# A relation projection in four row groups of TensorE, with two smaller moves between engines

**Trace summary.** How to read it: one execution, slowest core, us unless ns; L and a number is a source line. 1 busy time by engine, 2 the same in 40 slices (tenths; PEclk the granted TensorE clock), 3 DMA queues, 4 the chain that set the end, 5 groups by cost and what they waited for, 6 DMA issues and landing times. The chain is left out here.

```text
span 4854.7 us, 73948 instructions
## 1 busy us (share of the span) xinstructions
PE 2496.2 (51%) x11271; PEld 1750.0 (36%) x11272; DVE 2097.6 (43%) x5434; ACT 1406.9 (29%) x4627; POOL 2387.3 (49%) x2428
## 2 busy tenths in 40 slices
PE   5202646666512364665668255556355557255556
PEld 2102534444401253444443133334233335133334
DVE  7403974444501496444468133335133335133335
ACT  3102746666501364666667000001000003000002
POOL 6773026565375402555535655553555551655551
PEclk9556977777755697777789566667566668566667
DMA  4443433333243343433338322222222221322221
GB/s 131 121 110 90 128 102 100 104 105 88 60 123 100 113 127 101 125 98 101 92 85 267 89 78 82 78 82 69 84 79 83 78 82 37 86 81 79 79 82 36
DMA packets 347323, 465.58 MB, mean 96 GB/s; under 512 B 112217, under 2 KB 262972, under 8 KB 343812
## 3 DMA queue, kind: packets, MB, share of 16 engines
q0 software_dynamic: 111808, 284.19, 20.4%
q1 hardware_dynamic: 161972, 111.43, 8.1%
q10 hardware_dynamic: 73236, 67.28, 4.9%
HBM read 385.51 MB, written 76.97 MB: 95 GB/s over the span
## 5 line engine op out<-in xcount | busy, mean ns | idle before, releaser
L374 PE MATMUL t_ps<-t_ring,shared 128*128 x2640 | 1034.3, 557 | 988.1 <-ACTq L218 651.7
L179 POOL DMA_INDIRECT ring<-feat_d,srcC x784 | 757.3, 966 | 1051.7 <-ACTq L239 816.1
L374 PEld LDWEIGHTS t_ps<-t_ring,shared 128*128 128x128 f32 x2640 | 690.1, 279 | 1332.7 <-issue 1213.1
L179 POOL DMA_INDIRECT t_ring<-feat_d,srcC x756 | 723.4, 957 | 576.8 <-ACTq L213 321.2
L246 ACT ACTIVATE ring<-ring,exC 128x64 f32<-128x64 f32 x3136 | 818.0, 336 | 129.4 <-issue 128.1
L299 DVE TENSOR_TENSOR acc<-acc,t_ps 128x256 f32 x440 | 185.5, 422 | 895.5 <-PE t_ps L374 573.6
L374 PE MATMUL bank<-ring,arena 128*128 x1408 | 522.8, 507 | 74.0 <-ACT ring L246 27.1
L969 PE MATMUL wide<-arena 128*128 128x100 bf16 x4704 | 275.9, 216 | 465.7 <-issue 226.8
L179 POOL DMA_INDIRECT t_ring<-rel_d,relC x378 | 357.7, 946 | 317.3 <-ACTq L213 163.4
L568 POOL DMA_INDIRECT attr_d<-abuf,attr_pos x392 | 406.5, 1037 | 176.1 <-issue 119.1
L283 DVE TENSOR_SCALAR shared<-lane,dlocT,weightT 128x128 f32<-128x128 f32 x1320 | 400.5, 356 | 56.0 <-issue 45.6
(11 more groups left out here) (307 smaller groups left out, 2571.8 us busy)
## 6 DMA issues: line engine op xcount, KB each, us to landing
arena<-lo_d ACTq DMA_DIRECT2D x392, 128.0 KB
t_ring<-feat_d SPq DMA_DIRECT2D x1664, 1.0 KB
t_ring<-feat_d ACTq DMA_DIRECT2D x1664, 1.0 KB
rel_d<-mid_stage SPq DMA_DIRECT2D x25, 1024.0 KB
arena<-attr_d SPq DMA_DIRECT2D x98, 260.0 KB
abuf<-in_attr SPq DMA_DIRECT2D x56, 448.0 KB
t_ring<-rel_d SPq DMA_DIRECT2D x832, 1.0 KB
t_ring<-rel_d ACTq DMA_DIRECT2D x832, 1.0 KB
```

The lines of the kernel that those rows point to most:

```text
L179: pool.indirect_dma_start(out=ring[:, u % RING, j, 0:D], out_offset=None, in_=table, in_offset=bass.IndirectOffsetOnAxis(ap=index[:, u, j: ...
L374: last = pe.matmul(ps[k % NHOT][:, 0:g.width], hot[:, k % NHOT, j, :], ring[:, slot, j, 0:g.width], start=(j == 0), stop=(j == 1))
```

**Timings so far.**

| what | value |
|---|---|
| median of 3 runs | 4855.52 us (4851.53 to 4856.21) |
| profiled execution, its time and its span | 4857.3 us, 4854.7 us |
| granted TensorE clock, mean | 0.712 |
| busy over the span: PE, DVE, ACT, POOL | 51%, 43%, 29%, 49% |
| 2590 to 2610 us: PE, DVE, ACT busy | 18.77, 18.24, 16.99 us of 20; clock 1.00, DMA share 1.03, 285 GB/s |
| 2630 to 2650 us: PE, DVE, ACT busy | 19.91, 15.77, 18.80 us of 20; clock 1.00, DMA share 0.64, 263 GB/s |
| middle stage, last eviction starts | 2659.50 us |
| first instruction of the next stage | 2665.11 us |
| second stage, products of neighbouring tiles start | 3355.26 and 3356.34 us |

**Reference program.**

```python
# layer 3: 8 relations, 8 blocks of 32 x 32 each
msg = h[edge_src] * edge_norm[:, None]
agg = segment_sum(msg, edge_rel * N + edge_dst, R * N).reshape(R, N, 8, 32)
out = einsum('rnbi,rbio->nbo', agg, weight.reshape(R, 8, 32, 32))
# layer 4, first half: x is the layer-normed, rectified node matrix
h = relu(x @ w1 + b1)
```

**Change tried.** The zeros of `blocks` are no longer stored. A 32-row slice of `ht` meets a 32-row slice of the weights, 256 columns wide (eight relations times 32 outputs): eight such products per tile, in four row groups of the array, two for each PSUM bank. All of a tile's products now follow the transposes of the next tile. The bank's order of columns differs, so the eviction writes runs of 32 elements. From tile nine on VectorE evicts bank 3, and ScalarE the other three. GpSimd no longer clears `blocks`. In the second stage ScalarE does all rectifications and all copies of transposed tiles.

```diff
-            blocks = sb("mid_blocks", [P, KD, RELS, P], scope=scope)
+            blocks = sb("mid_blocks", [P, KD, RELS, SUB], scope=scope)
...
+            def related(n, b):
+                return stage[:, n % NST, :, :].rearrange("p r (c b o) -> p c r b o", c=KD, b=4)[:, :, :, b, :]
...
-                        sp.dma_start(blocks[here:here + SUB, b // 4, :, here:here + SUB], w[b])\
+                        sp.dma_start(blocks[here:here + SUB, b // 4, :, :], w[b])\
...
-                    pool.memset(blocks[:, :, :, :], 0.0).then_inc(s_zero, 1)
...
                     def relate(pe, n, c):
-                        for g in range(2):
-                            if n:
-                                pe.wait_ge(s_rc, 4 * (n - 1) + 2 * c + g + 1)
-                            pe.matmul(p_rel[2 * c + g][:, :], ht[:, n % 2, c * P:(c + 1) * P],
-                                      blocks[:, c, 4 * g:4 * g + 4, :], start=True, stop=True).then_inc(s_rel, 1)
+                        for b in range(4):
+                            if n and c == 0:
+                                pe.wait_ge(s_rc[b], n)
+                            rows = slice(SUB * b, SUB * b + SUB)
+                            last = pe.matmul(p_rel[b][:, c * D:(c + 1) * D], ht[rows, n % 2, c * P:(c + 1) * P],
+                                             blocks[rows, c, :, :].rearrange("i r o -> i (r o)"),
+                                             start=True, stop=True)
+                            if c == KD - 1:
+                                last.then_inc(s_rel[b], 1)
...
-                            relate(pe, n, 0)
...
-                            relate(pe, n, 1)
+                            for c in range(KD):
+                                relate(pe, n, c)
...
-                            for q in range(2, 4):
-                                copy_related(n, q)
+                            for b in range(2, 4 if n < 9 else 3):
+                                copy_related(n, b)
...
+                        n = i - 6
+                        if 9 <= n < NT:
+                            dve.wait_ge(s_rst[n % NST], 16 * (n // NST))
+                            dve.wait_ge(s_rel[3], n + 1)
+                            dve.tensor_copy(related(n, 3), p_rel[3][:, :].rearrange("p (c r o) -> p c r o", c=KD, r=RELS))\
+                               .then_inc(s_rc[3], 1)
                         dve.drain()
...
-                if LATE <= n + 2 < NT:
-                    dve_copy_turned(dve, n + 2)
...
-                if 1 <= j <= LATE:
+                if 1 <= j <= NT:
...
-                if j >= 5 and (j - 5) % 2 == 0:
+                if j >= 5:
                     act_rectify(act, 0, j - 5)
...
-                for n in range(1, NT, 2):
-                    pool_rectify(pool, n)
```

More of the change, by code:

```diff
@@ L46 @@
 LASTS = 14
-LATE = 13
 W_GAT = D + HEADS + 1
@@ L1252, in middle @@
         s_inx = [sem(f"mid_load_x{c}") for c in range(6)]
-        s_w, s_b, s_zero, s_deg, s_blocks = (
-            sem(x) for x in ("mid_weights", "mid_bias", "mid_zero", "mid_degrees", "mid_blocks"))
+        s_w, s_b, s_deg, s_blocks = (
+            sem(x) for x in ("mid_weights", "mid_bias", "mid_degrees", "mid_blocks"))
         s_zin = [sem(f"mid_z_in{k}") for k in range(6)]
@@ L1259, in middle @@
                              "mid_first", "mid_second"))
-        s_at, s_atc, s_sum, s_u, s_ht, s_htc, s_rel = (
+        s_at, s_atc, s_sum, s_u, s_ht, s_htc = (
             sem(x) for x in ("mid_attr_turned", "mid_attr_copied", "mid_attr_projected", "mid_sum_taken",
-                             "mid_turned", "mid_turn_copied", "mid_related"))
-        s_rc = sem("mid_rel_copied")
+                             "mid_turned", "mid_turn_copied"))
+        s_rel = [sem(f"mid_related{b}") for b in range(4)]
+        s_rc = [sem(f"mid_rel_copied{b}") for b in range(4)]
         s_rst = [sem(f"mid_rel_stored{k}") for k in range(4)]
@@ L1313, in _ @@
                     load_group(sp, 1)
-                    sp.wait_ge(s_zero, 1)
                     w = t["L2_gnn_weight"].rearrange("r (b i o) -> b i r o", b=8, i=SUB)
@@ L1322, in _ @@
                     for n in range(NT):
-                        sp.wait_ge(s_rc, 4 * n + 4)
+                        for b in range(4):
+                            sp.wait_ge(s_rc[b], n + 1)
                         sp.dma_start(rel_rows[n, :, :], stage[:, n % NST, :, :].rearrange("p r f -> p (r f)"))\
@@ L1398, in _, with copy_related @@
                         if 0 <= n < NT:
-                            relate(pe, n, 1)
+                            for c in range(KD):
+                                relate(pe, n, c)
                 @block.scalar
                 def _(act):
[L1403 to L1407, removed]
+                    def copy_related(n, b):
+                        act.wait_ge(s_rel[b], n + 1)
+                        act.copy(related(n, b), p_rel[b][:, :].rearrange("p (c r o) -> p c r o", c=KD, r=RELS))\
+                           .then_inc(s_rc[b], 1)
                     def copy_attr(k):
@@ L1444, in _ @@
                                 act.wait_ge(s_rst[n % NST], 16 * (n // NST))
-                            for q in range(2):
-                                copy_related(n, q)
+                            for b in range(2):
+                                copy_related(n, b)
                         if 2 <= i < NT + 4:
@@ L1526, in _ @@
                             if n >= 2:
-                                dve.wait_ge(s_rel, 4 * (n - 1))
+                                for b in range(4):
+                                    dve.wait_ge(s_rel[b], n - 1)
                             dve.tensor_copy(ht[:, n % 2, :], p_turn[n % 2][:, 0:D]).then_inc(s_htc, 1)
@@ L1600, in tail @@
                              "t_turn_copied", "t_zeroed"))
-        s_proj, s_bias, s_relu, s_relu_odd, s_htc_late = (
-            sem(x) for x in ("t_projected", "t_biased", "t_rectified", "t_rectified_odd", "t_turn_copied_late"))
+        s_proj, s_bias, s_relu = (sem(x) for x in ("t_projected", "t_biased", "t_rectified"))
         stored = [sem(f"t_stored{k}") for k in range(5)]
@@ L1617, in sp_store_feat @@
             for n in range(NT):
[L1618 to L1621, removed]
+                sp.wait_ge(s_relu, NT * z + n + 1)
                 sp.dma_start(feat_rows[n, :, :], stage[:, n % 5, :]).then_inc(stored[n % 5], 16)
@@ L1637, in pe_project @@
             last.then_inc(s_proj, 1)
[L1639 to L1652, removed]
         def group_of(n):
@@ L1704, in pe_normalise @@
                     pe.wait_ge(s_norm, n + 1)
-                    wait_copied(pe, n - 4)
+                    wait_from(pe, s_htc, n - 3)
                     for c in range(KD):
@@ L1710, in pe_normalise @@
                 if n >= 2:
-                    wait_copied(pe, n - 2)
+                    pe.wait_ge(s_htc, n - 1)
                     pe_project(pe, 0, n - 2, lambda c: ht[:, (n - 2) % 4, c * P:(c + 1) * P])
```

**Estimate beforehand.** The prediction took a full VectorE to pace most of the middle stage, with products setting the end only in the last six iterations. Sum: 4855.5 + 2 (middle) + 0.5 (projection), about 4858 us, range 4849 to 4865 us.

**After the run.** About level: a run takes 0.33% more time than it did.

The changed kernel takes 4868.63 us (median of 16 runs), the kernel before 4852.97 us (16 runs, these included the three above): a ratio of 1.0033, 95% interval 1.0019 to 1.0048. That is about 16 us slower, 9 to 23 us by the interval. Single runs of either kernel scatter by 28 to 32 us, so stages are compared by the traces.

What follows compares the result with a forecast made beforehand.

Steps and rivals of the forecast that it cites:

- The middle stage: Stage ending at about 2665 us: -1 + 6 - 4 + 1 = +2 us, so slightly longer.
- The products would bring only about 1 us in the first tiles: Middle stage, near the first tiles: while VectorE is full, faster products bring nothing but about 1 us.
- VectorE's copy costs 0.6 us in each of ten full iterations, 6 us: Middle stage from tile nine: VectorE's 512-element bank copy, estimated at 0.6 us, gives back 6 us over ten full iterations.
- The last iterations fall from 21.8 to 17.8 us: Middle stage, last six iterations, where products set the end: 17.8 us instead of 21.8 us with three ScalarE copies.
- Four row groups take a tile's products from nearly 4 us to near 1 us: Middle stage, TensorE: four 32-row products side by side cut a tile's time from nearly 4 us to near 1 us.
- 1 us comes back because stores queue: Middle stage, last six iterations: about 1 us of the gain returns because the 1 MB stores then queue.
- The projection stage pays 0 to 1 us: Feature projection, 3337 to 3375 us: ScalarE's 1.06 us a tile just fits TensorE's 1.08 us; adds 0 to 1 us.
- The strongest way to the other side: Middle stage: VectorE's copy fits its gaps and stores keep up, saving about 12 us, 4844 us; chance of faster 0.08.

**Why the prediction was wrong.**

**The verdict.** Forecast were 4858 us, 4849 to 4865 us, and a change within 0.2% with a chance of 0.83. Measured were 4868.63 us against 4852.97 us, ratio 1.0033 (1.0019 to 1.0048): slower by more than 0.2%, most likely. The middle stage, where the loss is, took 11.5 us more; the forecast said 2 us.

**The main cause.** The change moves all of a tile's products behind the transposes of the next tile, and with its 32-row products TensorE no longer keeps its full clock. The first makes a ring through two engines: ScalarE normalises the next tile, TensorE transposes it and multiplies the present one, ScalarE evicts that and normalises again. The second makes the ring long: from 2600 us on the granted clock is 0.50 (1.2 GHz; it was 1.00 before), and transposes and products take 2.67 us in place of the 1.56 us that they take at 2.4 GHz. VectorE's bank copy is a loss of like size beside it, and the two overlap. Four kernels, all with the new order, show this by the length of the middle stage (146.8 us before the change), each in one trace; parts in which such kernels do not differ vary by up to 1 us:

| bank 3 from tile nine evicted by | low clock | TensorE kept at full clock by additional products |
|---|---|---|
| VectorE (the change) | 158.3 us | 152.2 us |
| ScalarE | 157.2 us | 146.7 us |

Taking away VectorE's copy alone gives back 1.1 us, keeping the clock alone 6.1 us, both together 11.6 us, as much as the whole loss. With both, the whole kernel was at 1.0005 (0.9990 to 1.0019) of before; with ScalarE's evictions and the low clock it was at 1.0030 (1.0015 to 1.0045). Taking the copy away also lets VectorE clear `acc`, a 5.39 us instruction behind its loop, under the last evictions again; that is part of the lower row. By place, the 11.5 us are 1.5 us won up to VectorE's iteration 14, 5.3 us lost between iterations 14 and 24, 4.7 us lost from there to the last eviction, and 3.0 us lost behind it.

**The products would bring only about 1 us in the first tiles, as VectorE is full.** Right: 1.5 us up to iteration 14. VectorE was busy for 18.57 of 20 us, its drains fill the rest.

**VectorE's copy costs 0.6 us in each of ten full iterations, 6 us.** Right in size. The copy takes 0.67 us, full iterations went from 4.37 to 4.97 us, and the stage lost 5.3 us between iterations 14 and 24. But it was not the only thing that set them: with the copy back on ScalarE they stayed at 4.91 us, because by then the ring was that long.

**The last iterations fall from 21.8 to 17.8 us, as fast products no longer set their end.** This is the step that failed. From VectorE's opening of iteration 24, the last with full work, to the start of the last eviction it took 25.5 us before and 30.2 us after, 4.7 us more and not 4 us less. The step named three copies on ScalarE and fast products, and took TensorE's work to be hidden, at a speed that TensorE then did not have. The diff showed that the first half of a tile's products, until then ahead of the next tile's transposes, went behind them, and no chain was drawn through that. With TensorE kept at its full clock by additional products, and nothing else altered, the same stretch took 24.3 us: the forecast had the direction right for a TensorE at full clock, but even there 1.2 us came back and not 4. With two banks' products put back ahead of the transposes (and ScalarE evicting all banks), full iterations late in the stage took 4.36 us and not 4.91 us at the same clock of 0.50, and from iteration 24 to GpSimd's first gather it took 32.6 us and not 39.9 us; yet that order let only two row groups work side by side, and early iterations grew from 4.74 to 6.08 us, so the whole stage stayed at 158.6 us. With all products put ahead it took 197.1 us, since the products then waited for banks that ScalarE evicts late.

**Four row groups take a tile's products from nearly 4 us to near 1 us.** Half right. At the full clock they took 1.22 us, at the clock that the kernel then got 2.09 us. That the clock could fall was not in the sum at all. The Trainium skill, "TensorE: Matmul & The Clock Gate", section "What's actually happening", says that the array's clock is gated by default and that recent busy-ness releases it; the fall at 10 to 11 of 20 us busy agrees. One trace here does not fit the word busy: with two banks' products ahead TensorE was shown busy for 20.00 of 20 us and was granted 0.50 all the time. So idle time alone does not explain the low clock; whether it is the products' 32 rows, no run separates.

**1 us comes back because stores queue.** Not seen. The DMA share from 2620 to 2660 us was 0.54 and 0.55, and no eviction waited for a store. In its place something unforeseen ended the stage: VectorE clears `acc`, 5.39 us, behind its last instruction of the loop. Its last bank copy kept it in the loop to the end, and the clearing came onto the path. With the clearing on GpSimd the stage took 155.0 us instead of 158.3 us, and 2.7 us of that lay behind the last eviction.

**The projection stage pays 0 to 1 us.** It paid nothing: 40.6 us before, 40.1 us after. That it just fits was right: ScalarE's 1.06 us a tile still fits under TensorE's 1.08 us.

**What stays open.** The middle stage explains 11.5 of about 16 us. The interval of the ratio, 9 to 23 us, holds 11.5, and untouched stages vary by some us from trace to trace; no further cause was looked for. The bank's new order of columns, evicted in runs of 32 elements, can't be much of it: a copy on ScalarE took 588 ns on average where it took 579 ns. Why TensorE was granted half the clock while it was busy all the time with products in pairs stays open.

The strongest way to the other side, a gain of 12 us because the copy fits in VectorE's gaps, had no gaps to use. The Trainium skill, "TensorEngine Tiling (Array Packing)", section "PSUM Bottleneck", advises to evict with both ScalarE and VectorE once tiling has made TensorE faster; here VectorE was full, and with TensorE kept at full clock its share of the evictions cost 5.5 us (152.2 against 146.7 us), 4.5 us of it between iterations 14 and 24.

**What to carry to other kernels.**

Before counting the gain of a faster engine, draw the ring that its instructions stand in, in their new order: what must end before each may start, and which engine comes back to it; work that is hidden by busy share can still be a link. Look too at what clock the faster work will leave the engine with, since all its other work runs at that clock: here a tile's transposes and products took 2.67 us at half of it and 1.56 us at the full one. When a copy goes to another engine, look at what that engine does after its loop, for it ends later now.

**What was not expected of the hardware.**

- Additional work made a stage shorter: eight unused 128x128 products behind each tile's, from iteration 17 on, raised the granted clock from 0.50 to 1.00 and took 10.5 us off a stage of 157.2 us (all evictions on ScalarE).
- A TensorE shown busy for 20.00 of 20 us stayed at a granted clock of 0.50 while it ran 32-row products in pairs of row groups with some full-height transposes; before the change it was busy for 19.91 of 20 us with 128-row products and had 1.00.
- Eight 32-row products of 256 columns took 1.22 us at the full clock and 2.09 us at half of it with four row groups side by side, and 3.81 to 4.36 us at half with two.
